# Second half of the linear attention moved into the first nine turns of graph attention; ternary steps and folds later; thresholds on VectorE

**Profiler page.** How to read it: one execution, slowest core, us unless ns; L and a number is a source line. 1 busy time by engine, 2 the same in 40 slices (tenths; PEclk the granted TensorE clock), 3 DMA queues, 4 the chain that set the end, 5 groups by cost and what they waited for, 6 DMA issues and landing times.

```text
span 704.9 us, 13376 instructions
## 1 busy us (share of the span) xinstructions
PE 613.6 (87%) x4374; PEld 489.1 (69%) x4374; DVE 499.3 (71%) x1532; ACT 395.6 (56%) x1176; POOL 281.0 (40%) x450
## 2 busy tenths in 40 slices
PE   6968669999876978787978879999999999999992
PEld 2546547888764864556656658888787788888882
DVE  1675998898978555878878468787888576445446
ACT  1522677887953336789797446655466474333230
POOL 0025786565652000446495273444455321222001
PEclk9978898999989999999998959999999999999997
DMA  8600015030003004000000000000001111000001
GB/s 236 232 1 0 2 27 182 18 106 1 1 1 150 1 0 175 6 2 1 1 1 2 1 1 1 1 2 2 1 1 47 46 46 46 1 1 1 1 0 60
DMA packets 7545, 24.82 MB, mean 35 GB/s; under 512 B 2125, under 2 KB 3085, under 8 KB 6861
## 3 DMA queue, kind: packets, MB, share of 16 engines
q1 hardware_dynamic: 7477, 23.97, 10.5%
HBM read 22.92 MB, written 1.05 MB: 34 GB/s over the span
## 4 chain that ended last, share of the span: by engine, by line
PE 61%; DVE 19%; ACT 9%; issue 7%; POOL 2%; DMA 1%; DVEq 0%; POOLq 0%; SPq 0%; ACTq 0%
PE bank L869 12%; PE bank L349 9%; PE bank L882 6%; PE bank L802 4%; PE bank L759 4%; PE bank L778 3%; PE bank L818 3%; DVE A L1359 3%; ACT A L1107 2%; PE bank L557 2%; ACT A L986 2%; DVE stat L1254 2%; PE bank L400 2%; DVE A L1368 2%; PE bank L570 2%
## 5 line engine op out<-in xcount | busy, mean ns | idle before, releaser
L349 PE MATMUL bank<-ident,A 128*128 128x128 f32 x864 | 127.7, 287 | 33.9 <-POOL A L1777 13.0
L349 PEld LDWEIGHTS bank<-ident,A 128*128 128x128 f32 x864 | 100.7, 147 | 53.3 <-issue 20.9
L1777 POOL TENSOR_SCALAR A<-A 128x256 f32<-128x256 f32 x128 | 83.4, 662 | 49.7 <-DVE A L1350 48.3
L1129 ACT ACTIVATE A<-bank,A 128x256 f32<-128x256 f32 x128 | 58.9, 472 | 55.6 <-DVE A L1587 55.6
L1804 POOL TENSOR_SCALAR A<-A 128x256 f32<-128x256 f32 x128 | 59.2, 479 | 66.1 <-DVE A L1581 65.5
L1804 POOL TENSOR_SCALAR A<-A,sum_d 128x128 f32<-128x128 f32 (+1 forms) x128 | 57.6, 468 | 62.5 <-DVE sum_d L1550 62.4
L869 PE MATMUL bank<-RF 128*128 128x512 f32 x288 | 67.7, 390 | 0.0
L1754 POOL TENSOR_SCALAR veps<-mean_var 128x4 f32<-128x4 f32 x12 | 3.7, 310 | 160.3 <-DVE mean_var L1257 160.1
L986 ACT ACTIVATE A<-A 128x256 f32<-128x256 f32 x128 | 63.5, 500 | 0.0
L869 PEld LDWEIGHTS bank<-RF 128*128 128x128 f32 x288 | 53.3, 188 | 10.6
L1107 ACT ACTIVATE A<-A,nmin_d 128x128 f32<-128x128 f32 (+1 forms) x128 | 56.6, 453 | 5.3 <-DVE nmin_d L1536 5.2
(11 more groups left out here) (183 smaller groups left out, 1522.5 us busy)
## 6 DMA issues: line engine op xcount, KB each, us to landing
MW<-moe_dram SPq DMA_DIRECT2D x8, 768.0 KB, 4.4
MW<-ffn_dram SPq DMA_DIRECT2D x3, 768.0 KB, 17.8
MW<-m_q_dram SPq DMA_DIRECT2D x2, 1024.0 KB, 7.7
MW<-m_o_dram SPq DMA_DIRECT2D x1, 2048.0 KB, 8.1
MW<-m_kcq_dram SPq DMA_DIRECT2D x2, 768.0 KB, 7.4
XT<-x_t_dram SPq DMA_DIRECT2D x2, 512.0 KB, 5.5
X<-x_dram SPq DMA_DIRECT2D x1, 1024.0 KB, 15.0
out_dram<-X SPq DMA_DIRECT2D x2, 512.0 KB, 2.6
```

Source lines behind the costliest of these rows:

```text
L349: return pe.transpose(dst, src, ident[:])
L1129: last = act.activation(pe_[:, n % 6, s * S:(s + 1) * S], bank[n % 3][:, s * S:(s + 1) * S], ACT.Exp, bias=nmax_e[:, n % 6, s:s + 1], accu ...
L1777: last = pool.tensor_scalar(w, w, sum_b[:, n % 4, s:s + 1], 1.0, ALU.mult, ALU.mult)
```

**Timings so far.**

- time, median of 3 (range): 704.27 us (703.2 to 708.74)
- the profiled execution: time, span: 706.91 us, 704.9 us
- busy: TensorE, VectorE, ScalarE, GpSimd: 613.6, 499.3, 395.6, 281.0 us
- chain that ended last, shares: TensorE 61%, VectorE 19%, ScalarE 9%, issue 7%
- mean granted TensorE clock: 0.944

**Task.**

```python
# 1: linear attention, 16 heads of 16
q, k, v = elu(x @ Wq.T) + 1, elu(x @ Wk.T) + 1, x @ Wv.T
z = 1 / (q . k.sum(tokens) + 1e-6)
y = (q @ (k.T @ v)) * z @ Wo.T
# 2: two graph attention layers on ctx_512 (4 graphs of 256 nodes, 8 heads of 32), x as adjacency
e = leaky_relu(attn_self[:, :, None] + attn_neigh[:, None, :], 0.2) + -1e10 * (1 - x)
h = elu(softmax(e) @ feat + b)
# 3: SwiGLU with ternary weights
w_q = clip(round(w / mean(abs(w))), -1, 1) * mean(abs(w))    # for w1, w3, w2
y = (silu(x @ w1q.T) * (x @ w3q.T)) @ w2q.T
```

**Modification.** TensorE's and VectorE's linear attention is cut into pieces. Half 0 runs as before. Half 1's pieces run inside turns 0 to 8 of graph attention: key-value products in turn 0, numerators in turns 1 and 2 (in banks 4 to 7), transposes in turns 3 and 4, the projection of one tile in each of turns 5 to 8; VectorE masks in turn 0 and divides one tile in each of turns 1 to 4; ScalarE moves the transposes in turn 4. The norm of half 1 goes from turns 2 and 5 to 9 and 12. The ternary steps go from turns 4 to 15 to every second turn from 12 to 28, the first folds from turns 22 to 39 to turns 33 to 44, the next by one or two turns. The comparison with the lower threshold, which GpSimd made for whole weights, is made on VectorE, 512 columns before each step. One buffer is moved, and a memset waits for another semaphore.

```diff
--- before.py
+++ after.py
@@ -63,11 +63,11 @@
 LN_EPS = 1e-5
 
 
-FOLDS = {22: (0, "g", 0, 6), 23: (0, "g", 1, 7), 30: (0, "b", 0, 4), 31: (0, "b", 1, 4), 32: (0, "b", 2, 4),
-         33: (0, "b", 3, 4), 35: (0, "c", 0, 5), 36: (0, "c", 1, 5), 38: (0, "c", 2, 6), 39: (0, "c", 3, 6),
-         46: (1, "g", 0, 4), 47: (1, "g", 1, 5), 48: (1, "b", 0, 4), 49: (1, "b", 1, 4), 50: (1, "b", 2, 4),
-         51: (1, "b", 3, 4), 60: (1, "c", 0, 7), 61: (1, "c", 1, 7), 64: (1, "c", 2, 0), 65: (1, "c", 3, 0)}
-TERNARY_STEPS = {4: (0, 0), 6: (0, 1), 7: (0, 2), 9: (1, 0), 10: (1, 1), 12: (1, 2), 13: (2, 0), 14: (2, 1), 15: (2, 2)}
+FOLDS = {33: (0, "g", 0, 4), 34: (0, "g", 1, 5), 36: (0, "b", 0, 5), 37: (0, "b", 1, 5), 38: (0, "b", 2, 5),
+         39: (0, "b", 3, 5), 40: (0, "c", 0, 6), 41: (0, "c", 1, 6), 43: (0, "c", 2, 4), 44: (0, "c", 3, 4),
+         47: (1, "g", 0, 4), 48: (1, "g", 1, 5), 50: (1, "b", 0, 5), 51: (1, "b", 1, 5), 52: (1, "b", 2, 5),
+         53: (1, "b", 3, 5), 60: (1, "c", 0, 7), 61: (1, "c", 1, 7), 64: (1, "c", 2, 0), 65: (1, "c", 3, 0)}
+TERNARY_STEPS = {12 + 2 * n: (n // 3, n % 3) for n in range(9)}
 NEG = -1e30
 
 
@@ -188,7 +188,7 @@
         abs_w = carve(MW, 4608, HC * D)
         hg_hi, hg_lo = carve(RA, 4096, HC, PT), carve(RA, 4096 + HC * PT, HC, PT)
         hg = carve(A1, 4096 + 2 * HC * PT, 2, PT)
-        fmin, a_tok, at0 = carve(A1, 8256, 3, 512), carve(A1, 9792, 2, D), carve(A1, 10816, 2, PT)
+        fmin, a_tok, at0 = carve(A1, 8256, 3, 512), carve(A1, 10304, 2, D), carve(A1, 10816, 2, PT)
         a_den = carve(A1, 11856, TPP, 2, 8)
         a_bc = carve(A1, 0, 4, D)
 
@@ -241,7 +241,7 @@
         b_lr, b_e, b_exp, b_rec, b_norm = (sem("b_" + n) for n in "lr e exp rec norm".split())
         b_pt, b_ev, b_av, b_m, b_em, b_h = (sem("b_" + n) for n in "pt ev av m em h".split())
 
-        sum_ps, sums_done, abs_done, below_done, quant = (sem("c_" + n) for n in "sum_ps sums abs below quant".split())
+        sum_ps, sums_done, abs_done, quant = (sem("c_" + n) for n in "sum_ps sums abs quant".split())
         h1_ps, c_silu, c_g, c_hi, c_lo = (sem("c_" + n) for n in "h_ps silu g hi lo".split())
 
 
@@ -269,6 +269,10 @@
         def head_graph(n):
 
             return 4 * (n % 16 // 8) + n % 4, n // 4 % 2
+
+        def nd_bank(p, tt):
+
+            return (4, 5, 6, 7)[tt] if p else tt
 
         def moved(by_dve, by_act, n):
             return (by_act if n % 2 else by_dve), n // 2 + 1
@@ -358,17 +362,6 @@
                         last = transpose(ps[:, tt * P:(tt + 1) * P], X[:, TPP * p + tt, c * P:(c + 1) * P])
                     last.then_inc(xt_ps, 1)
 
-            def project_out(L, p, banks, lhs, rhs, chunks):
-
-                for tt in range(TPP):
-                    n = L * TILES + TPP * p + tt
-                    if tt % 2 == 0:
-                        ps = claim(banks[tt // 2], (r_done, n + 2))
-                    for k in range(chunks):
-                        last = pe.matmul(ps[:, (tt % 2) * D:(tt % 2 + 1) * D], lhs(k, tt), rhs(k),
-                                         start=(k == 0), stop=(k == chunks - 1))
-                    last.then_inc(y_ready, 1)
-
             def project_piece(L, b, piece, lhs, rhs, chunks):
 
                 s, half = piece // 2, piece % 2
@@ -401,8 +394,7 @@
                                          start=(c == 0), stop=(c == 1))
                     last.then_inc(kv_ps, 1)
 
-            def linear_attention(p):
-
+            def key_values(p):
                 for j in range(2):
                     ps = claim(6 + j, (kvm_done, 2 * p + j + 1))
                     pe.wait_ge(f_done, 6 * p + 2 * j + 4)
@@ -414,26 +406,48 @@
                                              vo[p][:, tt, c, :], start=(s == 0), stop=(s == 1))
                     last.then_inc(kva_ps, 1)
 
-                for tt in range(TPP):
-                    ps = claim(tt, (a_tok_done, TPP * p + tt + 1))
-                    if tt % 2 == 0:
-                        pe.wait_ge(kvm_done, 2 * p + tt // 2 + 1)
-                    for c in range(2):
-                        last = pe.matmul(ps[:, c * NV:(c + 1) * NV], qf[p][:, c, tt * P:(tt + 1) * P],
-                                         kvm[:, tt // 2, c, :], start=True, stop=True)
-                    last.then_inc(nd_ps, 1)
-
-            def linear_out(p):
-                ps = [claim(4 + c, (at_done, 2 * p + c + 1)) for c in range(2)]
-                for tt in range(TPP):
-                    pe.wait_ge(a_tok_done, TPP * p + tt + 1)
-                    for c in range(2):
-                        last = transpose(ps[c][:, tt * P:(tt + 1) * P], a_tok[:, tt % 2, c * P:(c + 1) * P])
-                    last.then_inc(at_ps, 1)
-                pe.wait_ge(at_done, 2 * p + 2)
-                if p == 0:
-                    pe.wait_ge(ld["wo"], 16)
-                project_out(0, p, (6, 7), lambda k, tt: at0[:, k, tt * P:(tt + 1) * P], lambda k: wa_o[:, k, :], 2)
+            def numerators(p, tt):
+                ps = claim(nd_bank(p, tt), (a_tok_done, TPP * p + tt + 1))
+                if tt % 2 == 0:
+                    pe.wait_ge(kvm_done, 2 * p + tt // 2 + 1)
+                for c in range(2):
+                    last = pe.matmul(ps[:, c * NV:(c + 1) * NV], qf[p][:, c, tt * P:(tt + 1) * P],
+                                     kvm[:, tt // 2, c, :], start=True, stop=True)
+                last.then_inc(nd_ps, 1)
+
+            def turn_tokens(p, tt):
+                for c in range(2):
+                    ps = claim(4 + c, (at_done, 2 * p + c + 1)) if tt == 0 else bank[4 + c]
+                    if c == 0:
+                        pe.wait_ge(a_tok_done, TPP * p + tt + 1)
+                    last = transpose(ps[:, tt * P:(tt + 1) * P], a_tok[:, tt % 2, c * P:(c + 1) * P])
+                last.then_inc(at_ps, 1)
+
+            def attention_out(p, tt):
+                n = TPP * p + tt
+                if tt == 0:
+                    pe.wait_ge(at_done, 2 * p + 2)
+                    if p == 0:
+                        pe.wait_ge(ld["wo"], 16)
+                if tt % 2 == 0:
+                    claim(6 + tt // 2, (r_done, n + 2))
+                for k in range(2):
+                    last = pe.matmul(bank[6 + tt // 2][:, (tt % 2) * D:(tt % 2 + 1) * D], at0[:, k, tt * P:(tt + 1) * P],
+                                     wa_o[:, k, :], start=(k == 0), stop=(k == 1))
+                last.then_inc(y_ready, 1)
+
+            def second_half(k):
+
+                if k == 0:
+                    key_values(1)
+                elif k < 3:
+                    numerators(1, 2 * k - 2)
+                    numerators(1, 2 * k - 1)
+                elif k < 5:
+                    turn_tokens(1, 2 * k - 6)
+                    turn_tokens(1, 2 * k - 5)
+                elif k < 9:
+                    attention_out(1, k - 5)
 
 
             def node_features(lp, step):
@@ -523,6 +537,7 @@
                 for k in range(GN + 6):
                     if k + 2 < GN:
                         edge_sums(k + 2)
+                    second_half(k)
                     if k % 16 in FEATURE_STEPS and k // 16 < 3:
                         node_features(k // 16 + 1, FEATURE_STEPS[k % 16])
                     if k in FOLDS:
@@ -887,16 +902,19 @@
             pe.wait_ge(consts_ready, 1)
             project_in(0)
             project_in(1)
-            linear_attention(0)
+            key_values(0)
+            for tt in range(TPP):
+                numerators(0, tt)
             pe.wait_ge(ld["ident"], 16)
-            linear_out(0)
+            for tt in range(TPP):
+                turn_tokens(0, tt)
+            for tt in range(TPP):
+                attention_out(0, tt)
             weight_sums()
             for step in range(TPP + 1):
                 node_features(0, step)
             pe.wait_ge(casts_ready, 1)
             edge_sums(0)
-            linear_attention(1)
-            linear_out(1)
             stage_b()
             stage_c(0)
             stage_c(1)
@@ -987,6 +1005,8 @@
                                                   ACT.Exp, bias=nmax_b[:, n % 4, s:s + 1], scale=-1.0,
                                                   accum_out=sum_b[:, n % 4, s:s + 1])
                         last.then_inc(b_exp, 1)
+                    if k == 4:
+                        linear_out(1)
                     if k >= 11 and (k - 11) % 4 == 0 and k - 11 < GN:
                         f = (k - 11) // 4
                         act.wait_ge(b_m, f + 1)
@@ -1298,7 +1317,7 @@
                         dve.scalar_tensor_tensor(o, source(i), 0.0, fmin[:, n % 3, 0:w], ALU.max, ALU.add)\
                            .then_inc(f_done, 1)
 
-            def linear_attention(p):
+            def mask_values(p):
                 if p == 0:
                     dve.wait_ge(ld["block"], 16)
                 else:
@@ -1309,22 +1328,23 @@
```

(71 more changed lines are left out.)

**Forecast.** The prediction took VectorE to be the limit in the first turns. An earlier start of 14.7 us, less 5 for linear attention and 4.5 for comparisons, gave about 5 us: 704.3 - 5.3 = 699 us, 8 in 10 between 692 and 704.5.

**Effect.** Change in run time: -1.2%.

The changed kernel takes 696.18 us (median of 4, 695.85 to 697.94) against 703.74 us (median of 4, 702.84 to 708.74; the 704.27 us above is the median of three of these four): a ratio of 0.9884 between the means, 95% interval 0.9855 to 0.9914, 7.6 us less by the medians. Every profile is of one execution: that of the changed kernel took 697.94 us (span 696.1 us), that of the kernel before 706.91 us (span 704.9 us), both more than their medians.

A forecast was written before the change was run, and what follows sets the result against it.

The forecast's parts named there:

- At most 14.7 us can go: Half 1's linear attention ahead of graph attention: turns begin at about 52.5 us, not 67.2, saving at most 14.7 us.
- Some 5 us of linear attention on VectorE: First turns, VectorE already the limit: half 1's masks 1.0, division products 2.0, eight small operations at most 2.3 us.
- The comparisons on VectorE cost 4.5 us: Nine lower-threshold comparisons of 512 columns, new on VectorE: 3 to 6 us added, 4.5 likely; GpSimd relieved.
- The new turns of ternary steps and folds save little and lose little: Ternary steps go to turns 12 to 28, folds to turns where TensorE is nearly full; nothing allowed for it.
- The other side: Turns held by VectorE: sparser TensorE drops its clock, ten more turns lose half a microsecond over the gain each; near 708 us.

**Why the prediction was right.**

It gave 699 us, 692 to 704.5, and a gain of 5.3 us; 696.18 us was measured, a gain of 7.6 us or 1.2%. The case that came, faster by over 1%, had been given 0.39, and the one within 1% had been given 0.50.

The main cause of the gain is that graph attention's turns begin earlier, while TensorE does the linear attention of the second half between them. Each turn has one reciprocal on VectorE, by which the turns can be compared: turn 0's stands 11.25 us earlier than in the kernel before, and 5.03 us of that lead are left at the last turn. The start is that much earlier only because two parts of the change act together: the linear attention no longer stands ahead, and GpSimd no longer runs two comparisons of 5.47 us at the moment when VectorE normalizes the first half. With the first part alone, the comparisons left on GpSimd and the ternary steps and folds in their old turns, turn 0 led by 4.34 us and the kernel took 700.59 us; with both, and still the old turns, it led by 11.89 us and the kernel took 696.47 us. The whole changed kernel with the two comparisons added on GpSimd as mere load, which nothing reads, took 703.39 us.

The steps of the sum:

- *At most 14.7 us can go, since the turns begin at about 52.5 us in place of 67.2 us.* Right in kind: the first row minimum of the turns stands at 52.69 us. In the kernel before it stood at 63.20 us, though, not behind 67.2 us, so 10.5 us went there, and 11.25 us at turn 0's reciprocal. The first turns still wait for the key-value products (2.84 us) and VectorE's masks.
- *Some 5 us of linear attention on VectorE, which is the limit there.* Right as busy time: masks, sums, reciprocals and products of half 1 take 4.7 us (1.0 + 0.7 + 1.0 + 2.0), and VectorE was busy 19.79 of 20 us between 80 and 100 us. What they cost by themselves was not measured: other VectorE work left these turns, and the lead rose to 14.14 us by turn 6.
- *The comparisons on VectorE cost 4.5 us.* As busy time right: nine of 0.478 us are 4.3 us. As an effect wrong in sign, and this is the step that failed. With the linear attention spread and the old turns, moving the comparisons off GpSimd gave back more than it cost: 700.59 to 696.47 us. The prediction saw that GpSimd was relieved and gave that no price; the price was in VectorE's normalization of the first half, 10.40 us beside GpSimd's comparisons against 1.39 us without them, which the kernel before could not show in full, because there it ran at the comparisons' end and took 2.34 us.
- *The new turns of ternary steps and folds save little and lose little.* Right in sum: 696.47 us with the old turns, 696.18 us with the new. But two large terms cancel. At turn 33 the new turns had the changed kernel 11.49 us ahead, against 6.56 us with the old turns; by turn 46 it was 5.98 us ahead against 6.56 us, because the folds had been moved into turns with node features, where TensorE was busy 20.00 of 20 us (150 to 170 us).
- *The other side: TensorE falls to its lower clock in turns held by VectorE, about 708 us.* It did fall (0.76 from 80 to 100 us; 0.54 with the ternary steps and folds in their old turns), and VectorE stayed the limit there. In the last turns, where VectorE was not full, it did cost time: from turn 57's reciprocal to turn 63's the clock was 0.51 against 0.73 before, the same 66 matmuls took 12.36 us against 9.47 us, and the lead fell from 6.37 us to 5.03 us. That is 1.3 us, where this way had been put 9 us above the forecast.

That the sum came near is partly luck. Its terms add to 5.2 us; without the one for the comparisons they would give 14.7 - 5 = 9.7 us for the spread alone, and 3.7 us were measured (704.3 to 700.59 us): the sum took the start 4.2 us too early (14.7 in place of 10.5 us) and had no hold-up by GpSimd. The 4.5 us taken off for the comparisons stood in place of most of that. By the kernels measured, moving the comparisons on top of the spread is worth another 4.1 us, not a loss.

The measured gain is larger than the 5.03 us at the last turn. 0.66 us come from GpSimd's memset behind the turns, which no longer meets VectorE's last normalization there (3.69 to 1.39 us); the prediction left that out. The rest, 1.9 us by the medians and 3.3 us between the two profiled executions (706.91 and 697.94 us), falls into later stages whose code is unchanged. From the last turn's reciprocal to the end it is 497.1 us before, 493.4 us after and 491.8 to 494.9 us in five other kernels of this case. One of these five has the new turns and the comparisons on VectorE, but the linear attention and the memset as before; it took 493.0 us there. So a tail that short does not need the spread or the moved memset. From 410 to 440 us the granted clock was 0.76 before and 0.93 after; whether the difference belongs to the change or to how stretches of low clock happened to fall was not tried, and stays open.

That GpSimd's instruction holds VectorE's up is shown by the load: two of them make the four operations of that normalization 10.94 us long, one 4.95 us, none 1.39 us, with nothing else changed. The Trainium skill, "SBUF — State Buffer", section "Who interferes with whom", says that GpSimd shares a pair of SBUF ports with VectorE under an exclusive lock, and that a VectorE tensor_scalar from SBUF to SBUF can take that pair and then waits for the whole of a GpSimd instruction that came first. The traces agree: the longest single one of these operations took 5.535 us beside the comparisons of 5.47 us, and at most 0.575 us in the changed kernel. That a lock is the means is the page's word; the runs show the standstill.

**What to carry to other kernels.**

When work is pulled forward on one engine, look at what the others were doing in the gap that it enters: a GpSimd instruction that cost little beside a VectorE that was waiting may hold up the first operation that the new order puts beside it, and it is seen there as that operation's duration, not as a wait. A ledger of one instruction per turn, kernel against kernel, by its start, shows gains that are given back later (here 11.49 us at turn 33, 5.98 us at turn 46), which the sum of busy times hides. Before a block is spread over turns, mark for each turn which engine is full, and keep spread work, moved work and what was there already from meeting on the same one.

**What the runs showed of the hardware.**

- A GpSimd tensor_scalar of 1,536 columns (5.47 us) stopped VectorE's tensor_scalar of 256 columns from SBUF to SBUF until it ended (four operations took 10.94 us beside two of them, 1.39 us without); a GpSimd memset of 3,072 columns (2.66 us) did it too (3.69 us for the four). In both cases the profile counts the standstill as VectorE's busy time.
- The same comparison of 512 columns took 0.48 us on VectorE and up to 2.45 us on GpSimd.
- VectorE's row-minimum operation, which has two inputs in SBUF, was slowed at most, not stopped in this way. In the kernel before one began inside GpSimd's comparison of 2.45 us and ended before it, in 0.84 us; its neighbour, inside the same comparison, took 0.41 us:

```profile
86.59 2.45 POOL L1786 TENSOR_SCALAR WCa<-MW,neg_half 128x512 f32<-128x512 f32 x1
```

```profile
87.16 0.84 DVE L1359 CUSTOM_DVE_ANT_0 A<-A 128x256 f32<-128x256 f32 x1
87.93 0.08 DVE L1359 DVE_READ_ACCUMULATOR2_ANT A<- 128x1 f32 x1
87.93 0.41 DVE L1359 CUSTOM_DVE_ANT_0 A<-A 128x256 f32<-128x256 f32 x1
```
- The 66 matmuls from turn 57's reciprocal to turn 63's kept TensorE busy for 8.49 us at a granted clock of 0.85, 9.47 us at 0.73 and 12.36 us at 0.51, and the stretch took 11.62, 12.60 and 13.94 us.
